# An attention kernel with routed experts: the loop over the two middle batches written out

## The diff under test

On each of the four compute engines the loop `Fori(1, BATCH - 1)` over batches 1 and 2 becomes a Python loop: the body stands twice in the program, with constants where the batch register was in semaphore waits and addresses. The work and its order stay.

```diff
             attention_batch(0, True, False)
-            with act.Fori(1, BATCH - 1) as b:
+            for b in range(1, BATCH - 1):
                 attention_batch(b, False, False)
             attention_batch(BATCH - 1, False, True)
...
             attention_batch(0, True, False)
-            with dve.Fori(1, BATCH - 1) as b:
+            for b in range(1, BATCH - 1):
                 attention_batch(b, False, False)
             attention_batch(BATCH - 1, False, True)
...
             attention_batch(0, True, False)
-            with pool.Fori(1, BATCH - 1) as b:
+            for b in range(1, BATCH - 1):
                 attention_batch(b, False, False)
             attention_batch(BATCH - 1, False, True)
...
             attention_batch(0, True, False)
-            with pe.Fori(1, BATCH - 1) as b:
+            for b in range(1, BATCH - 1):
                 attention_batch(b, False, False)
             attention_batch(BATCH - 1, False, True)
```

## The program it belongs to

```python
q = _heads(x @ Wq + bq); k = _heads(x @ Wk + bk); v = _heads(x @ Wv + bv)
att = jnp.einsum('bhqd,bhkd->bhqk', q, k) * scale
att = jnp.where(causal[None, None], att, -jnp.inf)
y = jnp.einsum('bhqk,bhkd->bhqd', jax.nn.softmax(att, axis=-1), v)
qc = _heads(x @ Wcq + bcq); kc = _heads(cross_input @ Wck + bck); vc = _heads(cross_input @ Wcv + bcv)
attc = jnp.einsum('bhqd,bhkd->bhqk', qc, kc) * scale
y = y + jnp.einsum('bhqk,bhkd->bhqd', jax.nn.softmax(attc, axis=-1), vc)
...
x = x + jnp.tanh(g_xattn[0]) * _L0_xattn_ref(_layernorm(x, axis=-1), ctx_512, ...)
x = x + jnp.tanh(g_ffn[0]) * _L0_ffn_ref(_layernorm(x, axis=-1), ...)
```

## Baseline

| | |
|---|---|
| time, median of 3 | 844.38 us (840.67 to 847.34) |
| profiled execution's own time | 837.29 us |
| span in the profile | 835.4 us |
| PE busy | 783.3 us (94%) |
| DVE busy | 436.8 us (52%) |
| ACT busy | 407.7 us (49%) |
| POOL busy | 235.9 us (28%) |
| instruction queues q8 and q14 | 23 packets, 0.38 MB; 25 packets, 0.20 MB |

### Profiler output for the unedited kernel

One profiled execution on the slowest core, in us unless ns is written; L12 is line 12 of the kernel. 1 busy time (PEld: TensorE's weight loads), 2 busy tenths in 40 slices (PEclk: granted clock), 3 DMA queues, 4 the chain that ended last, 5 costly groups with the idle time before them and its releaser, 6 DMA issues. The chain is left out here.

```text
span 835.4 us, 13633 instructions
## 1 busy us (share of the span) xinstructions
PE 783.3 (94%) x4108; PEld 405.2 (49%) x4109; DVE 436.8 (52%) x653; ACT 407.7 (49%) x847; POOL 235.9 (28%) x275
## 2 busy tenths in 40 slices
PE   3998989999999989999999989999899999999993
PEld 2554433333434435343443346566566656666662
DVE  1669897777688767777785024733221222222220
ACT  1442257776777766677767942222133333333331
POOL 2775341211122111311113210067022222222222
PEclk9999999999999999999999999999999999999998
DMA  8486662333434313344400107893132323222231
GB/s 235 143 239 186 180 185 87 76 96 97 104 97 108 78 54 85 96 121 96 100 6 2 58 19 255 279 305 127 51 45 44 44 44 47 46 46 44 44 44 19
DMA packets 62448, 84.23 MB, mean 101 GB/s; under 512 B 8512, under 2 KB 49216, under 8 KB 62400
## 3 DMA queue, kind: packets, MB, share of 16 engines
q1 hardware_dynamic: 51712, 70.23, 30.0%
q0 software_dynamic: 7152, 9.34, 7.0%
q10 hardware_dynamic: 3536, 4.08, 1.7%
HBM read 51.96 MB, written 31.66 MB: 100 GB/s over the span
## 5 line engine op out<-in xcount | busy, mean ns | idle before, releaser
L538 ACT ACTIVATE arena<-ps 128x512 f32<-128x512 f32 (+3 forms) x512 | 251.8, 520 | 99.8 <-PE ps L1177 90.0
L714 DVE TENSOR_REDUCE maxes<-ps 128x2 f32<-128x1024 f32 (+3 forms) x256 | 255.1, 1022 | 75.7 <-PE ps L1165 58.9
L1318 PE MATMUL ps<-arena 128*128 (+1 forms) x440 | 206.9, 593 | 0.1
L1177 PE MATMUL ps<-arena 98*128 98x512 bf16 (+3 forms) x512 | 168.8, 344 | 11.8 <-ACT arena L538 5.5
L1162 PE MATMUL ps<-arena 96*128 96x512 bf16 (+3 forms) x512 | 139.3, 340 | 4.5 <-DVE maxes L714 3.2
L1177 PEld LDWEIGHTS ps<-arena 98*128 98x128 bf16 x512 | 48.1, 97 | 155.5 <-ACT arena L538 130.9
L874 DVE SCALAR_TENSOR_TENSOR arena<-arena,ps 128x512 f32<-128x512 f32 x55 | 37.8, 687 | 161.4 <-ACT arena L607 161.4
L1191 PE MATMUL ps<-arena 128*32 128x512 f32 (+3 forms) x1024 | 115.9, 524 | 2.6 <-issue 1.2
L1071 POOL DMA_INDIRECT out<-arena x39 | 60.6, 1553 | 181.8 <-ACT arena L618 174.1
L1332 PE MATMUL ps<-arena 128*128 (+1 forms) x440 | 105.7, 384 | 0.8 <-ACT arena L612 0.8
L1318 PEld LDWEIGHTS ps<-arena 128*128 128x128 f32 x440 | 78.5, 190 | 57.2 <-issue 54.5
(11 more groups left out here) (132 smaller groups left out, 633.5 us busy)
## 6 DMA issues: line engine op xcount, KB each, us to landing
stacks<-arena SPq DMA_DIRECT2D x32, 384.0 KB, 2.7
arena<-stacks SPq DMA_DIRECT2D x64, 192.0 KB, 3.5
arena<-in_We SPq DMA_DIRECT2D x24, 512.0 KB, 5.6
arena<-stacks SPq DMA_DIRECT2D x64, 128.0 KB, 3.5
arena<-routed_rows SPq DMA_DIRECT2D x39, 129.0 KB, 2.1
arena<-stacks SPq DMA_DIRECT2D x64, 64.0 KB, 3.7
routed_rows<-pad SPq DMA_DIRECT2D x9, 387.0 KB, 4.5
xall<-in_x SPq DMA_DIRECT2D x4, 512.0 KB, 9.1
```

The lines of the kernel that those rows point to most:

```text
L538: act.activation(prob[:, v % 4, h, q0:SEQ], ps[:, b_bank(b, g, h)[0], q0:SEQ], ACT.Exp, scale=SCALE).then_inc(exp_done, 1)
L714: dve.tensor_reduce(maxes[:, r, y, 2 * pair:2 * pair + 2, qt], ps[:, slot:slot + 2, 0:keys], AX, ALU.max).then_inc(a_maxed, 1)
L1177: pe.matmul(ps[:, bank, q0:SEQ], stk[0:STACKED, g, 2 * y + 1, h, P * j:P * j + P], stk[0:STACKED, g, 2 * y, h, q0:SEQ], start=True, stop=T ...
L1318: mm = pe.matmul(ps[:, 1 + 2 * m + r % 2], xT[:, r % 2, k], w13[:, e, m, k], start=k == 0, stop=k == KT - 1)
```

## Expected

It took the hand-over of two score banks between TensorE and ScalarE as the bound; 1.8 us for the jump plus 0.5 us for registers came off 844.4 us, giving 842.1 us, range 838.5 to 846.5.

## On the chip

Change in run time: -0.76%.

| | before | after |
|---|---|---|
| time, median | 841.35 us (836.89 to 849.46) | 836.07 us (831.71 to 838.25) |
| executions | 14 | 14 |
| profiled execution's own time | 837.29 us | 838.07 us |
| span in the profile | 835.4 us | 836.3 us |
| mean granted clock of TensorE in it | 0.993 | 0.989 |

The ratio after to before is 0.9924, 95% interval 0.9897 to 0.9951. The kernel before was measured again beside the new one, and its median moved from 844.38 to 841.35 us. The means of these executions are 842.2 and 836.2 us. Of the 35 executions of the kernel before that were timed beside the first experiments one, at 850.83 us, counts as slow and is left out wherever 34 are named. The two traced spans show no gain at all, so they have to be read by stretches.

The account below looks back on a forecast made before the run.

Parts of the forecast that it names:

- That the jump costs, and not the loop's body: Middle batches' loop: the cost shows where the loop jumps back, 1.8 us; register arithmetic inside the body seems hidden.
- The body's registers: Register arithmetic inside the loop body: allowed 0 to 2 us, 0.5 in the likeliest case.
- So the jump costs 1.8 us net: Jump back from batch 1 to 2: batch 1 takes 98.4 us, batch 2 without a jump 96.6 us.
- noise that stays: Three earlier times of the kernel before, 840.67 to 847.34 us; their spread made most of the forecast range.
- The base and the range: Whole kernel: starting time 844.4 us, forecast range 838.5 to 846.5 us.
- the forecast gain of 2.3 us: Loop written out: 1.8 us for the jump plus 0.5 us for registers, 0.3% of the time.
- The way to the other side: Longer straight-line program: two late instruction fetches of 2.5 us outweigh the gain, giving 847.1 us; given little chance.

Follow-up runs that it names:

- the first experiments: The timed follow-up kernels other than the last two (TensorE alone looped; VectorE and GpSimd looped), 12 executions each, beside the kernel before at 843.12 us.

## Review

### Why the prediction was wrong

**The main cause of the measured gain.** The time came from the one jump back from batch 1 to batch 2. ScalarE's jump stopped it about 2.5 us and lengthened the group of heads there by 1.8 to 1.9 us (24.98 us, and 24.88 us with ScalarE alone looped, against 23.06 us written out). The kernel before was traced in five executions, the first of them on the page before; in three, the second to the fourth, TensorE stopped 4.1 to 4.3 us at its jump, and the group then took 29.4 to 30.2 us. Over the five traces the group averages 28.13 us, 5.1 us more than written out; with 0.6 us in the other groups that makes 5.7 us. The spans of the timed executions average 840.1 us before (34) and 834.4 us after (14), which is 5.7 us as well. Five traces are few: their excess over 23.06 us runs from 1.9 to 7.1 us, so the mean is good to about 1 us, and that the two sums agree so closely is luck.

**That the jump costs, and not the loop's body: right.** With two loops of one turn, so that each loop ends but none jumps back, the kernel took 835.87 us against 836.07 us written out. The body's registers cost 0.6 us over the two batches by the traces (195.00 - 192.48 us, less the 1.9 us at the turn), and in the loops of one turn, which have none, the two batches took 192.49 us; the prediction had 0.5.

**"So the jump costs 1.8 us net": this step failed.** It took the cost from one traced execution, in which ScalarE's stop was the only one. The measured mean is 5.1 us. There was a sign: the traced execution took 837.29 us, less than each of the three timed ones (840.67 to 847.34 us), so the trace showed a cheap execution and missed what the others paid. The prediction read their spread as noise that stays; it is in part the thing that the change takes away. After it the times run from 831.71 to 838.25 us, half as far apart as the 836.89 to 849.46 us before.

What a stop costs also depends on whose it is. In the first trace ScalarE's stop of 2.49 us held TensorE's scores for 1.71 us:

```profile
305.62 0.39 PE L1177 MATMUL ps<-arena 98*128 98x512 bf16 x1 [1.71 <-ACT arena L538]
```

TensorE's stop of 4.24 us in the fourth trace was passed on whole, 4.57 us of waiting for ScalarE. The prediction priced the first kind only.

**Which engines: only in part.** With ScalarE alone written out the kernel took 839.13 us, with ScalarE alone looped 839.02 us, with TensorE alone looped 839.1 us, each about 3 us above the 836.07 us of the written-out kernel. With VectorE and GpSimd looped it took 836.89 us, so their jumps show no cost. The ratios to the kernel before of the two kernels around ScalarE have intervals that reach 1.00 (0.9979, 0.9944 to 1.0015, and 0.9973, 0.9939 to 1.0006), so the split is rough. ScalarE alone looped is 1.1 us slower than the 1.8 us in its trace explain; half-speed stretches of TensorE's clock explain part at most (granted clock 0.9897 on average against 0.9906), and the rest is open.

TensorE's stop was seen only where ScalarE jumped back too. In the two traces in which TensorE jumped back and ScalarE was written out there is none, and with TensorE alone looped the times lie within 4.9 us (835.75 to 840.60), the slowest of them being the traced one, without a stop. An execution with a stop of the kind seen before would be expected 6 to 7 us above one without. Two traces are few for a stop that is missing in two of five anyway. Whether TensorE's stop needs ScalarE's fetch beside it wasn't tried, and what made the kernel with TensorE alone looped 3 us slower isn't shown.

**Where the stops come from: instructions.** Packets of the two instruction queues, first at the jump, for the execution before without TensorE's stop (302 to 304 us) and for the fourth trace, with it (same stretch, TensorE stopped from 303.99 us); then in the stretch from 320 to 400 us, wholly in batch 2, for the same two (queue, packets, MB, share of the DMA engines' time):

```profile
q14 instruction: 1, 0.01, 1.2%
```

```profile
q8 instruction: 2, 0.03, 12.2%
```

```profile
q10 hardware_dynamic: 528, 0.52, 1.9%
q14 instruction: 2, 0.02, 0.0%
```

```profile
q10 hardware_dynamic: 528, 0.52, 2.0%
q8 instruction: 5, 0.08, 0.4%
q14 instruction: 2, 0.02, 0.1%
```

Queue q8 is TensorE's by the counts of whole traces: 28 packets wherever TensorE did not jump back, whatever the others did, and 23 or 32 wherever it did. Queue q14 goes with ScalarE in the same way: 25 packets wherever ScalarE jumped back, 20 or 21 wherever not. In an execution without the stop TensorE ran batch 2 on instructions that it still held, five packets fewer than the straight line; in one with the stop it fetched the body again, four more. "Runtime: NRT & Kernel Launch" of the Trainium skill, section "Instruction fetch mechanics", says that a taken branch to a target outside the present window "forces a DMA fetch of the target page before execution can continue", and that the cost of straight-line fetching is mostly hidden. The traces agree at the turn: stops of 2.5 us on ScalarE and 4.1 to 4.3 us on TensorE at the jump, and neither where the engine was written out. They don't show what fills the stop: in the fourth trace the first two packets moved before 304 us, and TensorE started again at 308.23 us. Nor is every stop put down to "issue" a jump: TensorE has one of 2.4 us at 115 us, at the start of the attention, before and after alike. What decides in a given execution whether TensorE still holds the body wasn't tried.

**A second cost behind the stop: the clock.** The fourth trace of the kernel before: before the stop, during it, the 6.8 us behind it, and later. Then the kernel after over the two middle stretches (columns: stretch, length, busy us and count of PE, PEld, DVE, ACT and POOL, granted clock, DMA share, GB/s):

```profile
296.00:304.00 8.00, 7.77 (x63) 3.41 (x61) 4.83 (x7) 4.63 (x13) 1.90 (x3) 1.00 0.23 61
304.00:308.20 4.20, 0.00 (x0) 0.00 (x0) 1.42 (x2) 0.28 (x1) 0.63 (x1) 0.80 0.01 4
308.20:315.00 6.80, 6.73 (x28) 1.89 (x28) 2.79 (x3) 3.09 (x6) 0.00 (x0) 0.62 0.01 2
315.00:323.00 8.00, 7.84 (x49) 3.14 (x46) 7.00 (x9) 6.26 (x13) 1.28 (x2) 1.00 0.49 121
```

```profile
304.00:308.20 4.20, 4.11 (x30) 1.36 (x30) 4.20 (x5) 3.60 (x7) 0.63 (x1) 1.00 0.00 0
308.20:315.00 6.80, 6.64 (x40) 2.27 (x38) 5.92 (x8) 5.14 (x11) 1.01 (x2) 1.00 0.44 111
```

After a stop of 4.24 us the granted clock behind it is 0.62, between the levels of 1.2 and 2.4 GHz because the stretch holds both. The same work shows the cost: from the second key scores of batch 2 to the same matmul of line 1198 it is 315.91 - 309.48 = 6.43 us in the fourth trace,

```profile
309.48 0.63 PE L1177 MATMUL ps<-arena 98*128 98x512 bf16 x1
315.91 0.27 PE L1198 MATMUL ps<-ident,maxes 128*32 128x128 f32 x1
```

and 308.71 - 304.54 = 4.17 us after:

```profile
304.54 0.38 PE L1177 MATMUL ps<-arena 98*128 98x512 bf16 x1
308.71 0.27 PE L1198 MATMUL ps<-ident,maxes 128*32 128x128 f32 x1
```

So a stop of 4.2 us becomes 7.1 us of the group (30.16 - 23.06). Even the execution without TensorE's own stop can pay this: in the fifth trace TensorE waited 1.65 us for ScalarE, the granted clock from 306 to 314 us was 0.79, and the group took 26.07 us, where the first trace kept 1.00 and took 24.98 us.

**The base and the range: too narrow and too high.** The sum stood on a median of three executions, 844.38 us; eleven more brought it to 841.35 us. With the forecast gain of 2.3 us that base gives 839.0 us, 3 us above the measured 836.07 us. Of the miss of 6.0 us half is the base and half the jump.

**The way to the other side, late fetches in the longer straight line: not seen.** The prediction gave a small chance to new stops of 2.5 us in the written-out code. In the trace after ScalarE's exponentials had one wait with nothing named, of 0.3 us, and the only one of TensorE's matmuls of over 0.7 us is the 2.4 us at 115 us that it has before as well.

### What to carry to other kernels

A trace is one execution: set its own time beside all times of the kernel before a stop is priced from it, and when it is among the cheapest, look for a cost that it happened to miss. A hardware loop of few turns with a long body, here about 96 us a turn, can cost a fetch of instructions at its jump back, on more than one engine. The stop that lengthened the group most, TensorE's, was not the one that the first trace showed. Writing the loop out took away the stops and with them half of the spread of the times.

### What the runs showed of the hardware

- The same program at the same jump either fetched TensorE's instructions again (32 packets, stop of 4.1 to 4.3 us) or did not (23 packets, no stop), from one execution to the next.
- The clock of TensorE fell for a stretch in places where TensorE had paused, and not in every execution: in the kernel after at the start and end of the attention (0.79 and 0.76 granted over 8 and 7 us), in the kernel before not there (1.00). With the first place the loop began 1.9 us later.
- By the product of span and granted clock the written-out kernel is steady: 825.0 to 827.7 us over 14 executions, against 827.9 to 834.4 us over 34 executions of the kernel before.
